# A two-layer graph network kernel: every matmul issued as four column tiles of 32, and TensorE's program written out for all batches

## The diff under test

Each full-width matmul becomes four, one for each 32 columns of the stationary operand, with the same moving operand, each writing 32 partitions of the output. The transpose becomes a matmul by the identity in the same form. The contraction is left as it was. TensorE's loop over the graphs 2 to 63 is replaced by a Python loop, so its instructions are written out for all 64 graphs; the other engines keep their loops. Semaphore waits and increments are unchanged in number and place.

```diff
+            def tiled(to, stationary, moving, start, stop):
+                for c in range(0, 128, 32):
+                    last = pe.matmul(to[c:c + 32, :], stationary[:, c:c + 32], moving, start=start, stop=stop)
+                return last
+
             def products(s, p, base):
...
                 for half in range(2):
                     for e in range(UNITS):
-                        last = pe.matmul(ring[:, 2 * TURN[p] + half, HID * e:HID * (e + 1)], h[:, p % HRING, half * UNITS + e, :], w2m[:, :],
-                                         start=True, stop=True)
+                        for c in range(0, 128, 32):
+                            last = pe.matmul(ring[c:c + 32, 2 * TURN[p] + half, HID * e:HID * (e + 1)], h[:, p % HRING, half * UNITS + e, c:c + 32], w2m[:, :],
+                                             start=True, stop=True)
                 last.then_inc(a_made, 1)
...
-                pe.matmul(misc[:, 0, :], xs[:, :], ahat_t[:, :], start=True, stop=True).then_inc(supp_made, 1)
+                tiled(misc[:, 0, :], xs[:, :], ahat_t[:, :], True, True).then_inc(supp_made, 1)
...
-                pe.transpose(misc[:, 2, :], x1s[:, :], ident[:, :]).then_inc(x1t_made, 1)
+                tiled(misc[:, 2, :], x1s[:, :], ident[:, :], True, True).then_inc(x1t_made, 1)
...
-            iteration(1, True, False)
-            with pe.Fori(2, BATCH) as s:
-                iteration(s, False, False)
-            iteration(BATCH, False, True)
+            for s in range(1, BATCH + 1):
+                iteration(s, s == 1, s == BATCH)
             contract_half(BATCH, 1)
             add_b2(BATCH)
```

More of the change, by code:

```diff
@@ L694, in add_b2 @@
                 pe.wait_ge(b2s, 2)
-                pe.matmul(contr[:, 0:HID], wn[:, :, :, :].rearrange("p q c e -> p (q c e)"), b2c[:, :], start=False, stop=True).then_inc(summed, 1)
+                tiled(contr[:, 0:HID], wn[:, :, :, :].rearrange("p q c e -> p (q c e)"), b2c[:, :], False, True).then_inc(summed, 1)
             def support(s):
@@ L702, in support @@
                 after_earlier(pe, uv_late, s - 1)
-                pe.matmul(misc[:, 0, :], xs[:, :], ahat_t[:, :], start=True, stop=True).then_inc(supp_made, 1)
+                tiled(misc[:, 0, :], xs[:, :], ahat_t[:, :], True, True).then_inc(supp_made, 1)
             def linear(s):
                 pe.wait_ge(supp_moved, s)
-                pe.matmul(misc[:, 1, :], supp_t[:, :], w0t[:, :], start=True, stop=True).then_inc(lin_made, 1)
+                tiled(misc[:, 1, :], supp_t[:, :], w0t[:, :], True, True).then_inc(lin_made, 1)
             def transpose_x1(s):
                 pe.wait_ge(x1_ready, s)
-                pe.transpose(misc[:, 2, :], x1s[:, :], ident[:, :]).then_inc(x1t_made, 1)
+                tiled(misc[:, 2, :], x1s[:, :], ident[:, :], True, True).then_inc(x1t_made, 1)
             def project(s):
                 pe.wait_ge(x1t_moved, s)
-                pe.matmul(misc[:, 3, :], w1a[:, :], x1t[:, :], start=True, stop=True)
-                pe.matmul(misc[:, 0, :], w1b[:, :], x1t[:, :], start=True, stop=True).then_inc(uv_made, 1)
+                tiled(misc[:, 3, :], w1a[:, :], x1t[:, :], True, True)
+                tiled(misc[:, 0, :], w1b[:, :], x1t[:, :], True, True).then_inc(uv_made, 1)
             def iteration(s, first, last):
```

## The computation

```python
# layer 0: graph convolution, residual, layernorm
A_norm  = d_inv_sqrt[:, :, None] * (A + I) * d_inv_sqrt[:, None, :]
support = einsum('bnm,bmf->bnf', A_norm, X)
x = layernorm(x + relu(einsum('bnf,of->bno', support, W) + b))
# layer 1: an edge network on all pairs of nodes
hi = einsum('bsh,hk->bsk', x, W1[:H]);  hj = einsum('bsh,hk->bsk', x, W1[H:])
h  = relu(hi[:, :, None, :] + hj[:, None, :, :] + b1)      # b x 128 x 128 x 128
y  = layernorm(einsum('bijk,kl->bijl', h, W2) + b2) * gamma + beta
out = einsum('bij,bijh->bih', adj, y)
return layernorm(x + out)
```

## Baseline

| | |
|---|---|
| time, median of 3 runs | 2469.41 us (2468.25 to 2469.57) |
| profiled execution | 2469.01 us, its span 2467.0 us |
| mean granted TensorE clock | 0.998 |
| TensorE matmuls busy | 2436.7 us (99%), 33,472 records |
| TensorE weight loads busy | 2391.4 us (97%), 33,472 records |
| VectorE busy | 2363.9 us (96%) |
| ScalarE busy | 2323.6 us (94%) |
| GpSimd busy | 789.7 us (32%) |

### One profiled run, no edit

How to read it: one execution, slowest core, us unless ns; L and a number is a source line. 1 busy time by engine, 2 the same in 40 slices (tenths; PEclk the granted TensorE clock), 3 DMA queues, 4 the chain that set the end, 5 groups by cost and what they waited for, 6 DMA issues and landing times.

```text
span 2467.0 us, 93157 instructions
## 1 busy us (share of the span) xinstructions
PE 2436.7 (99%) x33472; PEld 2391.4 (97%) x33472; DVE 2363.9 (96%) x8910; ACT 2323.6 (94%) x5761; POOL 789.7 (32%) x2058
## 2 busy tenths in 40 slices
PE   7999999999999999999999999999999999999997
PEld 6999999999999999999999999999999999999997
DVE  7999999999999999999999999999999999999996
ACT  7999999999999999999999999999999999999996
POOL 2233333332333333323333333233333332333332
PEclk9999999999999999999999999999999999999999
DMA  0000000000000000000000000000000000000000
GB/s 24 6 9 4 9 9 4 9 7 6 9 4 9 9 4 9 8 5 9 4 9 9 4 9 8 5 9 4 9 9 4 9 8 5 9 4 9 9 1 5
DMA packets 38467, 17.64 MB, mean 7 GB/s; under 512 B 4528, under 2 KB 38448, under 8 KB 38448
## 3 DMA queue, kind: packets, MB, share of 16 engines
q1 hardware_dynamic: 37584, 17.06, 2.4%
q10 hardware_dynamic: 864, 0.33, 0.1%
HBM read 13.18 MB, written 4.19 MB: 7 GB/s over the span
## 4 chain that ended last, share of the span: by engine, by line
PE 98%; ACT 1%; issue 0%; DVE 0%; POOL 0%; DMA 0%; SPq 0%; POOLq 0%; DVEq 0%
PE ring L670 74%; PE contr L686 20%; PE contr L695 1%; PE misc L715 1%; PE misc L716 1%; PE misc L707 1%; PE misc L703 1%; ACT a L568 0%; ACT h L559 0%; PE misc L711 0%; DMA betar<-in_beta 0%; SPq L233 0%; DVE h L397 0%; DVE st L405 0%; POOL l0rs L269 0%
## 5 line engine op out<-in xcount | busy, mean ns | idle before, releaser
L670 PE MATMUL ring<-w2m,h 128*128 128x128 f32 x16384 | 1897.8, 276 | 2.4 <-DVE h L397 2.4
L670 PEld LDWEIGHTS ring<-w2m,h 128*128 128x128 f32 x16384 | 1862.5, 192 | 16.0 <-issue 15.8
L405 DVE BATCH_NORM_STATS2 st<-a 128x6 f32<-128x256 f32 x4096 | 1436.1, 410 | 75.2 <-ACT a L568 63.6
L559 ACT ACTIVATE h<-uv 128x128 f32<-128x128 f32 x4096 | 1313.2, 411 | 0.1
L568 ACT ACTIVATE a<-ring 128x1024 f32<-128x1024 f32 x1024 | 1141.4, 1115 | 111.1 <-PE ring L670 111.1
L397 DVE TENSOR_SCALAR h<-uv 128x128 f32<-128x128 f32 x4096 | 953.6, 289 | 2.7 <-ACT uv L576 2.7
L686 PE MATMUL contr<-a,z 128*32 128x128 f32 x16384 | 501.7, 278 | 6.7 <-POOL z L305 6.7
L686 PEld LDWEIGHTS contr<-a,z 128*32 128x32 f32 x16384 | 465.1, 108 | 23.1 <-POOL z L305 6.9
L289 POOL TENSOR_TENSOR nw<-y,var 128x64 f32<-128x64 f32 x128 | 46.0, 360 | 824.1 <-ACT y L594 824.1
L278 POOL TENSOR_SCALAR sq<-st,b2len,sums 128x64 f32<-128x64 f32 x128 | 92.2, 721 | 244.7 <-DVE st L405 244.7
L328 POOL TENSOR_SCALAR eprs<-epmv 128x1 f32<-128x1 f32 x64 | 18.8, 294 | 246.4 <-DVE epmv L451 246.4
(11 more groups left out here) (63 smaller groups left out, 847.8 us busy)
## 6 DMA issues: line engine op xcount, KB each, us to landing
nodes<-in_x SPq DMA_DIRECT2D x64, 64.0 KB, 1.7
adjn<-in_adj SPq DMA_DIRECT2D x64, 64.0 KB, 1.9
adjt<-in_adj_t SPq DMA_DIRECT2D x64, 64.0 KB, 1.8
out<-adjn SPq DMA_DIRECT2D x64, 64.0 KB, 1.6
ident<-in_ident ACTq DMA_DIRECT2D x1, 64.0 KB, 2.1
w0t<-in_w_t ACTq DMA_DIRECT2D x1, 64.0 KB, 2.3
b0r<-in_b ACTq DMA_DIRECT2D x1, 64.0 KB, 2.9
w2raw<-in_w SPq DMA_DIRECT2D x1, 64.0 KB, 2.8
```

The source lines that it names most:

```text
L405: last = ve.bn_stats(st[:, n0:n0 + 2, :].rearrange("p e c -> p (e c)"), a[:, g, 2 * b * HID:2 * b * HID + 2 * HID])
L559: last = ac.activation(h[:, p % HRING, half * UNITS + e, :], uv[:, late, 1, :], ACT.Relu, bias=uv[:, late, 0, i:i + 1])
L670: last = pe.matmul(ring[:, 2 * TURN[p] + half, HID * e:HID * (e + 1)], h[:, p % HRING, half * UNITS + e, :], w2m[:, :], start=True, stop=True)
```

## Timing with the edit

The kernel now needs 2.8% more time.

The changed kernel takes 2539.78 us (2525.83 to 2550.63, 4 runs) against 2469.49 us before (2468.25 to 2469.74, 4 runs). The ratio is 1.0283, 95% interval 1.0231 to 1.0334. The forecast of 2455 us and its chance of 0.50 for a faster kernel did not come true. The profiled execution took 2538.01 us, its span 2536.0 us, the granted TensorE clock 0.998, as before.

What follows compares the result with a forecast made beforehand. TensorE was taken as the bound: 17 to 34 us more for cut matmuls, 36 us less for changes of form, the branch's 15.8 us nearly all hidden. The sum, 2 to 19 us less, taken as 14, gave 2455 us, range 2425 to 2560.

Steps and rivals of the forecast that it cites:

- TensorE bounds the kernel: Whole kernel: TensorE busy 99% of the span, its chain 98% TensorE; ScalarE and VectorE could follow a TensorE 2% quicker.
- A quarter tile costs 28.4 ns, four cost 114 ns: Full-width matmuls cut in four: about 1 to 2 ns more per record, 17 to 34 us over 17,088 full records.
- The changes between full-width and 32-column matmuls: Around each contraction on TensorE: 0.28 us for the change of form goes away, 36 us less over 128 contractions.
- The loop's branch: TensorE's loop over graphs: removing it takes away 64 issue gaps of weight loads, 15.8 us, nearly all of it hidden.
- The way to the other side: TensorE's issue at its limit: waits of 1,024 groups add 44 us, 2,500 us, more if code arrives late; slower 0.38.

## Looking back

### Why the prediction was wrong

**The main cause.** Cut in four, the matmuls use up their code faster than it is brought, because the next packet is asked for only after one has been begun. Code comes in 16 KB packets (669 packets, 10.96 MB), each of 127 matmuls with their weight loads. In column tiles these ran in 3.43 us. The fetch of the next packet started a median 1.16 us after a packet was begun, took 1.04 us, and TensorE ran on no earlier than 1.19 us after it had landed, 1.40 us at the median of the gaps: about 3.6 us in all, an estimate from medians. So at 385 of 669 packet ends TensorE stood still, mostly for 0.14 to 0.68 us. The issue gaps of the products and the contraction came to 142 us; the kernel before had none ahead of a narrow (32-column) weight load. Two pairs of runs show it. With the products of 6 of 16 pairs tiled in stretches of at most 320 records, and the program written out as well, the kernel had no such gap and took 2449.49 us, 0.8% less than before. With 12 of 16 pairs tiled, long stretches gave 57 us of gaps, and the same matmuls with the same 573 packets in short stretches gave 4 us. Writing the program out is not the cause: with every matmul at full width it took 2469.03 us, as before.

**TensorE bounds the kernel: right.** It held 94% of the chain after the change, with 3% issue, time in which TensorE waited for no engine.

**A quarter tile costs 28.4 ns, four cost 114 ns: too high where code is there, and the wrong number for a long stream.** The tiled products ran at 27.0 ns, 108 ns for four, against 112 ns for a full one. They are 4 ns cheaper, not 2 ns dearer, which over 17,088 full records is an estimated 68 us less, where the sum of the prediction had 17 to 34 us more. But the number was read from a contraction of 128 matmuls, which is one packet of code, with slow full-width work on both sides of it in which the next packets could arrive. No stretch of the kernel before used up two packets of short instructions in a row. This is the step that failed: the pace of a short burst was taken for the pace of a stream of 84,992 records, and the sum had no term for code that comes late. That term was 142 us.

**The changes between full-width and 32-column matmuls cost 0.28 us per contraction, 36 us in all, and go away: right in kind.** With 12 of the 16 pairs tiled, in four stretches a graph instead of one, the changes of form came back and took what the gaps had cost: 2483.7 against 2484.69 us. The expected 3 x 0.28 x 64 = 54 us and the 53 us of gaps saved cancel. Of the 54 us, the gaps ahead of full-width weight loads show 48.4 - 13.5 = 35 us; the rest was not measured by itself. The Trainium skill, TensorEngine Tiling (Array Packing), Key Properties, says that changing the tiling mode drains TensorE; the 0.2 us gap ahead of full-width weight loads agrees.

**The loop's branch left 64 gaps, 15.8 us: a misreading.** With the loop written out and nothing else changed the gaps were still 15.7 us and the time 2469.03 us against 2469.57. They are changes of form, and so part of the 0.28 us per contraction.

**The way to the other side: named, and not priced.** The prediction said that code might arrive late in a 10 MB program, and put 44 us on the issue of waits instead. The waits were not it: the tiled stretches ran at 13.5 ns an instruction wherever code was there. Taken together, 2540 - 142 = 2398 us is an estimate of what the change would bring with code always at hand. No run shows it, and with VectorE busy 2371 us it is close to the next bound. Against 2469 us that is 71 us less, more than was forecast, and the late code took twice that back. The range reached up to 2560 us with late code named but no cost worked out for it, so that 2540 us lies inside it is in part luck.

The Trainium skill, Runtime: NRT & Kernel Launch, Instruction fetch mechanics, says that instructions are refilled in 16 KiB blocks of 256 and that the cost of crossing a block is mostly hidden. The size agrees with the packets here: 16 KB, and 171,332 instructions in 669 packets, 256.1 each. Hidden it was with full-width matmuls, where 266 packets cost nothing; with long runs of narrow ones it was not, and there the measurement decides.

**What stays open.** Why the next fetch starts 0.85 us after a packet is begun at one time and 1.66 us at another, and why it starts earlier (0.38 us at the median with 6 pairs tiled) where full-width work stands between, was not tried; nor was how much code exactly is held ahead. That it is little rests on one fetch for each packet begun, on gaps that are rare at the first three packet ends of a tiled stretch and frequent from the fifth on, and on the runs with short stretches.

### What to carry to other kernels

Count instructions as a stream that has to be fetched: in the changed kernel TensorE was brought 16 KB, 256 instructions, each 3.4 to 4.2 us, so that a form which needs an instruction every 13.5 ns ran at full pace only in bursts. It is the turn-round of one fetch that counts here, not the bandwidth: the transfer took 1.04 us of it, and behind the branch of the loop with 6 tiled pairs two packets' fetches started 0.83 us apart. A pace read from a burst shorter than two packets says nothing on a long stream; look for "issue" gaps ahead of the weight loads that stand an equal number of instructions apart. Before a loop body is made larger, ask whether it still stays in the engine, since a loop that must be fetched again can cost far more than the same code written out.

### What the runs showed that was not expected

- A loop body on TensorE of about 4 packets (68 KB) was fetched once; one of about 6.5 packets (414 / 64, 106 KB) was fetched in each turn, and the loop then cost 6.4 us a turn against the same code written out: a standstill of 4.05 us at the median of 62, and the clock at its 1.2 GHz level (0.50 granted) for some 5 us behind it. With 10.5 packets to a body it was 8.8 us, with two standstills a turn, of 4.21 and 2.54 us in the turn looked at. The page on Runtime: NRT & Kernel Launch of the Trainium skill says in the same section that a taken branch to code that isn't held forces a fetch before execution goes on; these runs agree.
- Four column tiles of 32 took 108 ns for each record of a full-width fp32 product where the undivided record took 112 ns, 4% less, with the same moving operand sent four times. Why it is less was not tried.
- The time against the share that is tiled is not a line: 2469 us with none, 2449 with 6 of 16 pairs, 2485 with 12, 2487 with 14, 2540 with 16.
